# Attention scores from two fp16 parts of q and k and one matmul each, instead of three bf16 parts and two matmuls

**Trace summary.** How to read it: one execution, slowest core, us unless ns; L and a number is a source line. 1 busy time by engine, 2 the same in 40 slices (tenths; PEclk the granted TensorE clock), 3 DMA queues, 4 the chain that set the end, 5 groups by cost and what they waited for, 6 DMA issues and landing times. The chain is left out here.

```text
span 2445.4 us, 48663 instructions
## 1 busy us (share of the span) xinstructions
PE 1927.1 (79%) x12428; PEld 1055.3 (43%) x12557; DVE 1639.8 (67%) x4289; ACT 1103.5 (45%) x1792; POOL 1688.1 (69%) x1184
## 2 busy tenths in 40 slices
PE   7969999999999999999957739956777777310797
PEld 3423333333333333333336628843444444200697
DVE  5757777777777777777737754426888888660353
ACT  6734555555555545555535515522444444212243
POOL 3437888888888888888847753348788886217465
PEclk9978999999999999999975559978899999655899
DMA  6863222221222222122113324340000000122332
GB/s 192 274 217 111 69 61 60 69 67 54 68 67 60 62 69 66 55 69 67 40 59 104 119 83 126 125 156 25 18 17 20 20 19 9 39 56 103 86 103 66
DMA packets 159713, 192.86 MB, mean 79 GB/s; under 512 B 28793, under 2 KB 113792, under 8 KB 159648
## 3 DMA queue, kind: packets, MB, share of 16 engines
q1 hardware_dynamic: 144384, 161.69, 21.7%
q0 software_dynamic: 13824, 29.43, 3.7%
q10 hardware_dynamic: 1440, 1.06, 0.1%
HBM read 110.48 MB, written 82.10 MB: 79 GB/s over the span
## 5 line engine op out<-in xcount | busy, mean ns | idle before, releaser
L612 DVE TENSOR_REDUCE halfmax<-p_m 128x1 f32<-128x512 f32 x1024 | 665.1, 680 | 247.7 <-PE p_m L500 228.3
L481 POOL TENSOR_TENSOR sum_p<-sum_p,probs 128x1024 f32<-128x1024 f32 x320 | 754.1, 2357 | 39.7 <-ACT probs L607 20.8
L607 ACT ACTIVATE probs<-p_s 128x1024 f32<-128x1024 f32 x512 | 522.3, 1025 | 483.7 <-PE p_s L525 413.6
L500 PE MATMUL p_m<-ka,qa 128*128 128x512 bf16 x992 | 384.7, 388 | 40.5 <-DMA vh<-v 19.1
L525 PE MATMUL p_s<-qb,kb 66*128 66x512 bf16 x1024 | 390.8, 382 | 15.3 <-ACT probs L607 9.6
L524 PE MATMUL p_s<-qa,ka 128*128 128x512 bf16 x927 | 353.6, 381 | 3.3 <-ACT probs L607 0.9
L532 PE MATMUL p_o<-probs,vh 128*32 128x256 f32 x4096 | 274.0, 385 | 0.0
L481 POOL TENSOR_TENSOR sum_p<-probs 128x1024 f32<-128x1024 f32 x64 | 150.3, 2348 | 138.1 <-ACT probs L607 138.1
L1503 PE MATMUL ln_p_cum<-ln_kv,c_tri 128*128 128x512 f32 (+1 forms) x384 | 175.2, 601 | 71.2 <-POOL ln_kv L1447 71.2
L500 PEld LDWEIGHTS p_m<-ka,qa 128*128 128x128 bf16 x1024 | 99.6, 97 | 243.7 <-DVE halfmax L612 149.9
L1161 ACT ACTIVATE e_h<-e_p_h,e_w 128x256 f32<-128x256 f32 x316 | 126.3, 474 | 169.8 <-PE e_p_h L1140 169.6
(11 more groups left out here) (282 smaller groups left out, 3063.6 us busy)
## 6 DMA issues: line engine op xcount, KB each, us to landing
qa<-q SPq DMA_DIRECT2D x128, 128.0 KB, 2.6
ka<-k SPq DMA_DIRECT2D x128, 128.0 KB, 2.8
e_xb<-xs SPq DMA_DIRECT2D x40, 257.0 KB, 2.7
e_xb<-xs SPq DMA_DIRECT2D x78, 128.0 KB, 2.0
ys<-e_y SPq DMA_DIRECT2D x78, 128.0 KB, 1.9
v<-pj_v SPq DMA_DIRECT2D x8, 1024.0 KB, 5.0
qb<-q SPq DMA_DIRECT2D x64, 128.0 KB, 2.8
kb<-k SPq DMA_DIRECT2D x64, 128.0 KB, 2.9
```

Of the source, the lines that this page charges most:

```text
L481: nc.gpsimd.tensor_tensor(sum_p[s % 2][:, :], (sum_p[s % 2] if n else probs[0])[:, :], probs[k][:, :], ALU.add).then_inc(sum_p_d, 1)
L500: nc.tensor.matmul(max_bank(s, n)[:, :], qa[s][:, (n // 2) * P:(n // 2 + 1) * P], ka[s][:, (n % 2) * HALF:(n % 2 + 1) * HALF], start=True, ...
L607: nc.scalar.activation(probs[k][:, :], p_s[k % 2][:, :], ACT.Exp, scale=SCALE).then_inc(probs_d, 1)
L612: nc.vector.reduce_max(halfmax[s % 2][:, n % 2, n // 2:n // 2 + 1], max_bank(s, n)[:, :], AX.X).then_inc(max_read, 1)
```

**Timings so far.**

| what | us |
|---|---|
| time, median of 3 runs (2445.51 to 2449.56) | 2447.26 |
| span of the profiled execution | 2445.4 |
| TensorE busy in it | 1927.1 (79%) |
| GpSimd busy | 1688.1 (69%) |
| VectorE busy | 1639.8 (67%) |
| ScalarE busy | 1103.5 (45%) |

**Task.**

```python
x = L0_attn_x
x = x + _L0_attn_ref(_layernorm(x, axis=-1), Wq, Wkv_down, Wk_up, Wv_up, Wo)
...
def _L0_attn_ref(x, Wq, Wkv_down, Wk_up, Wv_up, Wo):
    q = (x @ Wq.T).reshape(b, t, N_HEADS, HEAD_DIM)
    kv_latent = x @ Wkv_down.T
    k = (kv_latent @ Wk_up.T).reshape(b, t, N_HEADS, HEAD_DIM)
    v = (kv_latent @ Wv_up.T).reshape(b, t, N_HEADS, HEAD_DIM)
    scale = HEAD_DIM ** (-0.5)
    scores = jnp.einsum('bqhd,bkhd->bhqk', q, k) * scale
    attn = jax.nn.softmax(scores, axis=-1)
    out = jnp.einsum('bhqk,bkhd->bqhd', attn, v)
```

**Modification.** q and k become two fp16 parts each. So that these fit in fp16's range, bounds of the norms are worked out on chip from the weights before the first group (`weight_squares`, `bounds`, `scale_weights`), and Wq and Wk_up are multiplied by powers of two; the exponential's scale takes the product back out. The three products hi.hi, hi.lo and lo.hi lie below one another on 96 rows, with two more rows for the maxima, so that a score half is one matmul of 98 rows, and a maxima half one of 96. The middle part goes, with its copies on ScalarE and GpSimd's subtraction in the projection; a head has five loads instead of seven. GpSimd's sums for the denominators are as they were. Waits and names that follow from this are left out here.

```diff
...
-        hi, mid, lo = (sb(f"pj_{n}", [P, 4, GT], BF16) for n in ("hi", "mid", "lo"))
-        rest = sb("pj_rest", [P, 4, GT])
+        hi, lo = (sb(f"pj_{n}", [P, 4, GT], F16) for n in ("hi", "lo"))
...
-                    for part, plane, ready, sent in ((0, hi, hi_d, hi_out), (1, mid, mid_d, mid_out), (2, lo, lo_d, lo_out)):
-                        store(g, part, plane, ready, sent, 0, q3)
-                        store(g, (part + 1) % 3, plane, ready, sent, 1, k3)
+                    for s, dram in ((0, q2), (1, k2)):
+                        store(g, 0, hi, hi_d, hi_out, s, dram)
+                        store(g, 1, lo, lo_d, lo_out, s, dram)
...
             pe.wait_ge(w_in, 64)
-            groups(pe, iteration)
+            pe.wait_ge(squares_d, 3)
+            norms = p_v[:, :, :].rearrange("p t w -> p (t w)")
+            nc.tensor.matmul(norms[:, 0:HW0 + LR], c["ones"][:, :], squares[:, 0:HW0 + LR], start=True, stop=True)
+            nc.tensor.matmul(norms[:, 512:512 + HW0], c["ones"][0:LR, :], squares[0:LR, HW0 + LR:2 * HW0 + LR],
+                             start=True, stop=True).then_inc(norms_d, 1)
+            for g in (-2, -1):
+                iteration((g // 2, g % 2))
+            pe.wait_ge(scaled_d, 2)
+            groups(pe, iteration, 0)
...
-            def middle(g, s):
-                n = number(g)
-                act.wait_ge(rest_d, 2 * n + s + 1)
-                from_first(act, mid_out, n * 64)
-                nc.scalar.copy(mid[:, 2 * s:2 * s + 2, :], rest[:, 2 * s:2 * s + 2, :]).then_inc(mid_d, 1)
...
+            act.wait_ge(bounds_d, 4)
+            nc.scalar.activation(bound[:, 0:2], bound[:, 0:2], ACT.Sqrt).then_inc(bound_root, 1)
...
-                from_first(dve, lo_d, 2 * n + s - 1)
+                from_first(dve, lo_out, n * 64)
                 cols = slice(2 * s, 2 * s + 2)
-                nc.vector.tensor_tensor(rest[:, cols, :], p_qk[:, cols, :], hi[:, cols, :], ALU.subtract).then_inc(rest_d, 1)
+                nc.vector.tensor_tensor(lo[:, cols, :], p_qk[:, cols, :], hi[:, cols, :], ALU.subtract).then_inc(lo_d, 1)
+
+            def weight_squares():
+
+                dve.wait_ge(w_in, 64)
+                nc.vector.tensor_tensor(squares[:, 0:HW0], wq[:, :], wq[:, :], ALU.mult).then_inc(squares_d, 1)
...
+            def bounds():
+
+                norms = p_v[:, :, :].rearrange("p t w -> p (t w)")
+                dve.wait_ge(norms_d, 1)
+                nc.vector.tensor_reduce(bound[:, 0:1], norms[:, 0:HW0], AX.X, ALU.max).then_inc(bounds_d, 1)
...
+            def scale_weights():
...
+                dve.wait_ge(bound_root, 1)
+                step(nc.vector.reciprocal(power[:, :], bound[:, 0:2]))
+                step(nc.vector.tensor_scalar(power[:, :].bitcast(I32), power[:, :].bitcast(I32), 0x7F800000, None, ALU.bitwise_and))
+                step(nc.vector.tensor_scalar(power[:, :], power[:, :], F16_BOUND, None, ALU.mult))
+                nc.vector.tensor_scalar(wq[:, :], wq[:, :], power[:, 0:1], None, ALU.mult).then_inc(scaled_d, 1)
+                nc.vector.tensor_scalar(wku[:, :], wku[:, :], power[0:LR, 1:2], None, ALU.mult).then_inc(scaled_d, 1)
...
-            groups(dve, iteration)
-
-        @block.gpsimd
...
-                        nc.gpsimd.tensor_tensor(lo[:, cols, :], rest[:, cols, :], mid[:, cols, :], ALU.subtract).then_inc(lo_d, 1)
...
+            weight_squares()
+            bounds()
+            iteration((-1, 0))
+            iteration((-1, 1))
+            scale_weights()
+            groups(dve, iteration, 0)
...
-        KB = 2 * DH0 + 2
+        KA, KB = 3 * DH0, 3 * DH0 + 2
         Q = T // 4
-        qa = [sb(f"qa{s}", [P, T], BF16) for s in range(SLOTS)]
-        ka = [sb(f"ka{s}", [P, T], BF16) for s in range(SLOTS)]
-        qb = [sb(f"qb{s}", [KB, T], BF16) for s in range(SLOTS)]
-        kb = [sb(f"kb{s}", [KB, T], BF16) for s in range(SLOTS)]
+        qa = [sb(f"qa{s}", [KB, T], F16) for s in range(SLOTS)]
+        ka = [sb(f"ka{s}", [KB, T], F16) for s in range(SLOTS)]
...
-            nc.tensor.matmul(max_bank(s, n)[:, :], qa[s][:, (n // 2) * P:(n // 2 + 1) * P],
-                             ka[s][:, (n % 2) * HALF:(n % 2 + 1) * HALF], start=True, stop=True).then_inc(max_scores, 1)
+            nc.tensor.matmul(max_bank(s, n)[:, :], qa[s][0:KA, (n // 2) * P:(n // 2 + 1) * P],
+                             ka[s][0:KA, (n % 2) * HALF:(n % 2 + 1) * HALF], start=True, stop=True).then_inc(max_scores, 1)
...
-            nc.tensor.matmul(p_s[k % 2][:, q], ka[s][:, cols], qa[s][:, q], start=True, stop=False)
-            mm = nc.tensor.matmul(p_s[k % 2][:, q], kb[s][:, cols], qb[s][:, q], start=False, stop=True)
+            mm = nc.tensor.matmul(p_s[k % 2][:, q], ka[s][:, cols], qa[s][:, q], start=True, stop=True)
...
-                        nc.scalar.activation(probs[k][:, :], p_s[k % 2][:, :], ACT.Exp, scale=SCALE).then_inc(probs_d, 1)
+                        nc.scalar.activation(probs[k][:, :], p_s[k % 2][:, :], ACT.Exp, scale=ESCALE[:, 0:1]).then_inc(probs_d, 1)
...
```

More of the change, by code:

```diff
@@ L40 @@
 SCALE = float(DH0) ** -0.5
+F16_BOUND = 2.0 ** 12
+MAX_UNIT = 2.0 ** 14
 H1, DH1 = 16, 8
@@ L113, in _, with project @@
             pool.wait_ge(done, 4)
-def project(nc, c, X, x_in, w, q3, k3, v0):
+def project(nc, c, X, x_in, w, q2, k2, v0, ESCALE):
     with ExitStack() as ctx:
@@ L131, in project @@
         lat = sb("pj_lat", [LR, GT])
-        hi, mid, lo = (sb(f"pj_{n}", [P, 4, GT], BF16) for n in ("hi", "mid", "lo"))
-        rest = sb("pj_rest", [P, 4, GT])
+        hi, lo = (sb(f"pj_{n}", [P, 4, GT], F16) for n in ("hi", "lo"))
+        squares, bound = sb("pj_squares", [P, 2 * HW0 + LR]), sb("pj_bound", [P, 3])
+        power = sb("pj_power", [P, 2])
         vs = sb("pj_v", [P, H0, KT, DH0])
@@ L140, in project @@
         (w_in, stats_d, var_d, root_d, rstd_d, xn_d, pxT_d, xT_d, plat_d, lat_d, pqk_d, hi_d,
-         rest_d, mid_d, lo_d, pv_d, v_d, hi_out, mid_out, lo_out, v_out, passed) = (
+         lo_d, pv_d, v_d, hi_out, lo_out, v_out, passed, squares_d, norms_d, bounds_d, bound_root, scaled_d) = (
             sem(n) for n in ("w_in", "stats", "var", "root", "rstd", "xn", "pxT", "xT",
-                             "plat", "lat", "pqk", "hi_d", "rest_d", "mid_d", "lo_d", "pv",
-                             "v_d", "hi_out", "mid_out", "lo_out", "v_out", "passed"))
+                             "plat", "lat", "pqk", "hi_d", "lo_d", "pv",
+                             "v_d", "hi_out", "lo_out", "v_out", "passed", "squares", "norms", "bounds",
+                             "bound_root", "scaled"))
         x_arrived = [sem(f"x_in{i}") for i in range(2)]
@@ L162, in from_first, with groups @@
                 eng.wait_ge(sem, value)
-        def groups(eng, iteration):
-            for g in range(-2, 2):
+        def groups(eng, iteration, first=-2):
+            for g in range(first, 2):
                 iteration((g // 2, g % 2))
@@ L207, in _ @@
             sp.wait_ge(hi_out, GROUPS * 64)
-            sp.wait_ge(mid_out, GROUPS * 64)
             sp.wait_ge(lo_out, GROUPS * 64)
@@ L227, in iteration @@
                     nc.tensor.matmul(p_lat[0:LR, :], wd[:, :], xT[:, :], start=True, stop=True).then_inc(plat_d, 1)
-                    from_first(pe, rest_d, 2 * n - 1)
+                    from_first(pe, lo_d, 2 * n - 1)
                     for cc in range(2):
@@ L232, in iteration @@
                     pe.wait_ge(lat_d, n + 1)
-                    from_first(pe, rest_d, 2 * n)
+                    from_first(pe, lo_d, 2 * n)
                     for cc in range(2):
@@ L285, in iteration @@
                     nc.scalar.copy(xT[:, :], p_xT[:, :]).then_inc(xT_d, 1)
-                if exists(g):
-                    middle(g, 0)
                 if exists(after(g, 2)):
                     normalise(after(g, 2))
-                if exists(g):
-                    middle(g, 1)
+            act.wait_ge(bounds_d, 4)
+            nc.scalar.activation(bound[:, 0:2], bound[:, 0:2], ACT.Sqrt).then_inc(bound_root, 1)
             groups(act, iteration)
@@ L323, in remainder @@
                 dve.wait_ge(hi_d, 2 * n + s + 1)
-                from_first(dve, lo_d, 2 * n + s - 1)
+                from_first(dve, lo_out, n * 64)
                 cols = slice(2 * s, 2 * s + 2)
-                nc.vector.tensor_tensor(rest[:, cols, :], p_qk[:, cols, :], hi[:, cols, :], ALU.subtract).then_inc(rest_d, 1)
+                nc.vector.tensor_tensor(lo[:, cols, :], p_qk[:, cols, :], hi[:, cols, :], ALU.subtract).then_inc(lo_d, 1)
+            def weight_squares():
+                dve.wait_ge(w_in, 64)
+                nc.vector.tensor_tensor(squares[:, 0:HW0], wq[:, :], wq[:, :], ALU.mult).then_inc(squares_d, 1)
+                nc.vector.tensor_tensor(squares[:, HW0:HW0 + LR], wd[:, :], wd[:, :], ALU.mult).then_inc(squares_d, 1)
+                nc.vector.tensor_tensor(squares[0:LR, HW0 + LR:2 * HW0 + LR], wku[:, :], wku[:, :],
```

(61 more changed lines are left out.)

**Effect.** Faster: a run takes 3.7% less time than it did.

The kernel took 2357.45 us (median of 4 runs, 2352.36 to 2359.01) against 2448.11 us for the kernel before (median of 4): a ratio of 0.9628, 95% interval 0.9611 to 0.9645, or 91 us less. The prediction was 2398 us, with a range that reached down to 2355: the direction was right, the gain was almost twice the one forecast, and the time lies 2.5 us inside the lower end of the range.

The account below looks back on a forecast made before the run. The prediction took TensorE in lockstep with VectorE to bound the heads, and TensorE's own work the projection after the change; -38 - 16 + 6 = -48 us gave 2398 us, range 2355 to 2420.

Parts of the forecast that it names:

- The sum of the prediction: Whole kernel: -38 us in the heads, -16 in the projection, +6 for the scales, -48 us in all.
- most of the 3.5 us a head would turn into waiting: Attention heads: 16 matmuls go, 3.5 us of TensorE a head; most not on the path, leaving 0.6 us gain a head.
- three of a head's four blocks would gain 0.2 us each and the one with VectorE full nothing: Attention heads: first reduction starts 0.22 us earlier in three blocks, the third gains nothing; 0.6 us a head.
- the term was sized at 38 us: Attention heads: 0.6 us a head, 15.8 instead of 16.4 us, over 64 heads, 38 us less.
- GpSimd's sums would stay below the head: Attention heads: six sums of 2.36 us, 14.1 us, stay below a head of 15.8 us.
- the projection would gain 16 us and pay 6 for the scales: Projection: 1 us of about 9 a group saved, 16 us less; the scale search before the first group costs 6.
- TensorE might be granted a lower clock for its gaps, at a price of 80 us: Attention heads: one head in eight at half speed adds about 80 us, giving 2477 us; chance of slower 0.04.

**Why the direction was right and the gain twice as large.**

The main cause of the gain is the second matmul of each score half: with that matmul alone put back, on row counts like those it had, the changed kernel took 2429.0 us instead of 2357.5, and a head 16.47 us instead of 15.31, where the kernel before had 16.46. The other 19 us are mainly the projection, which now stores two parts instead of three: with a third store put back alone the kernel took 2374.5 us, 17 us more. The sum of the prediction was 43 us short on the gain, and only the low end of its range took that in.

**That most of the 3.5 us a head would turn into waiting: right.** Sixteen matmuls at 0.22 us went from TensorE in each head, and 1.15 us of time. The prediction named the two PSUM banks of the maxima and VectorE's reductions as what holds the rest. From 600 to 1000 us the waits of a maxima's weight load for a reduction (total, times, longest; an earlier matmul can still be running in them) were, before and after:

```profile
PEld p_m L500 <- DVE halfmax L612: 52.1, 171, 0.6
```

```profile
PEld p_m L531 <- DVE halfmax L644: 124.5, 208, 1.2
```

With the reductions cut to half the columns the head fell to 14.5 us; with GpSimd's sums cut to half the columns instead, it stayed at 15.31 to the hundredth. After the change VectorE's reductions, in turn with TensorE's maxima, hold the head, and not GpSimd, although GpSimd is the engine with the higher busy share (91.5% of the stretch from 600 to 800 us, VectorE 81.8%).

**That three of a head's four blocks would gain 0.2 us each and the one with VectorE full nothing: the shape was right, the size was not.** This is the step that failed. The four blocks of a head, in TensorE's order from the one with the turn of the maxima, took 5.10, 3.72, 3.92 and 3.72 us before and 4.67, 3.32, 4.00 and 3.31 after: three gained 0.40 to 0.43 instead of 0.2, and the full one gained nothing (it lost 0.08). The prediction kept, behind each pair of reductions, the 0.2 us that the profile before showed between the pair's end and the fourth maxima matmul, as if that were the time a reduction's signal takes. In fact TensorE was still busy then. The pair ended at 808.89 + 1.34 = 810.23 and the weight load of the maxima half started at 810.29, but two matmuls of scores had to start first:

```profile
810.00 0.38 PE L524 MATMUL p_s<-qa,ka 128*128 128x512 bf16 x1
...
810.22 0.38 PE L525 MATMUL p_s<-qb,kb 66*128 66x512 bf16 x1
```

The matmul at 810.43 was the first free place: the twelfth matmul of a block that began at 808.03, and eleven at 0.217 are 2.39. So the matmuls were the limit of that block, and the reductions a close second, 0.15 us behind. After the change the same pair ends at 814.24 and the matmul starts at 814.29, 0.05 us later. The 0.40 us are 0.21 from the earlier first reduction, as forecast, 0.14 to 0.15 from the signal that takes 0.05 and not 0.2, and 0.05 from a pair that took 1.29 instead of 1.34.

The number was in the trace before, where nothing else stood in the way, at the start of the heads, when TensorE makes only maxima. From the timeline of the kernel before:

```profile
165.37 1.29 DVE L612 TENSOR_REDUCE halfmax<-p_m 128x1 f32<-128x512 f32 x2 [17.10 <-remote]
...
166.71 1.03 PE L500 MATMUL p_m<-ka,qa 128*128 128x512 bf16 x2 [0.96 <-DVE halfmax L612]
```

The pair ends at 166.66, and the matmul that waited for it starts at 166.71, with 0.96 us of idle time before it. That is a signal's time: 0.05 us. Over 64 heads the term was sized at 38 us; the heads from first to last gave about 71.

**That GpSimd's sums would stay below the head: right, but close.** The forecast was 14.1 us of sums in a head of 15.8; with their gaps they take 14.5, and the head 15.3. With the reductions halved every denominator waited for its sum, and the head stopped at 14.5; with reductions and sums both halved it went to 13.4. At the very end, where no maxima are made any more, GpSimd did set the pace: the halved sums took 10.7 us off between the last maxima matmul and the last matmul of the heads, and none between the first maxima matmul and the last.

**That the projection would gain 16 us and pay 6 for the scales: both right, and one term was left out.** A group went from 8.3 (forecast as about 9) to 7.3 us, 15 us over fifteen, and the first group's copy of v came 6.8 us later (5.1 to 6.8 in the runs with the same projection). TensorE's own work then bounds the groups, as forecast: it is busy 20.00 of every 20 us from 20 to 120 us, where it was busy 16.5 to 19.9. What was left out is the drain: from the last group's copy of v to the first weight load of the heads it was 17.7 us and is 11.4. Of these 6.3 us, 4.6 lie before the last store of the projection was issued: it came 5.9 us after that copy and now comes 1.3 after it. Another 1.7 lie in the first head's loads, which are five instead of seven. Together the projection and its drain gave 14.4 us, where 10 were forecast.

With the third store back and nothing else, the groups were at 8.4 us again, with ScalarE's copies waiting for their buffer, although the copies and subtractions that went had not come back: the stores are enough to hold the groups at the old length. What the copies and subtractions would do by themselves was not run. Of the 4.6 us in the drain the third store is half: with it back, the last store came 3.6 us after the copy of v. In the kernel before, the last store also stood behind one that waited for GpSimd's last subtraction (147.71 to 151.91 us). Part of the groups' length is the clock: the granted clock was 1.00 in each 20 us from 20 to 140 us after the change, 0.83 in one of them before (80 to 100) and in two with the third store (60 to 80, 100 to 120), partly the lower level, 1.2 GHz, each time after TensorE had stood idle for 0.8 to 2.0 us at a time. How much of the 1 us a group that is was not separated.

**That TensorE might be granted a lower clock for its gaps, at a price of 80 us: it was not.** The granted clock is 1.00 in all stretches from 200 to 1100 us after the change, with TensorE busy 180 of every 200 us.

**What to carry to other kernels.**

A wait in a profile is the signal's own time only where the waiting engine was idle; where it was working through its queue, the gap between producer and consumer is the consumer's backlog, and it goes with the work that is taken out. Before a matmul is removed from a stream that alternates with another engine's reads, place both engines' work of one block on a line, find which comes last and by how much, and take the time of a signal from a stretch where the consumer had nothing else to do. When the removed work also fed a store, count the drain behind the last group, with the loads that follow it, as well as the groups.

**What the runs showed of the hardware that was not expected.**

Matmuls of 64 and 34 rows between matmuls of 96 rows cost much more than their places. With a second matmul of 34 rows put behind a first one of 64, starts that follow one another were 0.22 to 0.23 us apart from a 64-row to a 34-row one, as among the matmuls of 66 to 128 rows in the other kernels (0.22), but 0.31 to 0.33 wherever the stream passed between these and a 96-row one, and there the weight load was not started under the matmul before it. With two such passages for each score half a head took 19.5 us, against 16.47 with 96 and 66 rows, and 2648 us against 2429 in all. Part of that is the clock: the granted clock from 600 to 1000 us was 0.97 on average, and in the 4 us from 806 us 0.63, partly the lower of the two levels, 1.2 instead of 2.4 GHz, after a block in which TensorE had passed between the two kinds around every score half; there sixteen products with v took 1.94 us instead of 1.07. How much of the 3 us a head is clock and how much is passages was not separated. The Trainium skill, "TensorEngine Tiling (Array Packing)", section "Tiling Modes", under "Key Properties", states: "Changing tiling mode (not just tile) drains the TensorE". It lists 64 rows as a mode of its own beside 128; the trace fits that, with 0.09 to 0.10 us more for each passage, but it does not show which mode a matmul ran in.

The exponential over 128 x 1024 took 1025 ns with its scale as a constant, and 1113 with the scale read from a column of memory, in every kernel that has the change: 88 ns, or 0.7 us of ScalarE a head, which has the room. The Trainium skill, "ScalarE: Activation LUTs", section "What ACT_TABLE_LOAD costs", gives about 93 ns for each operand of 128 x 1 that an activation reads by pointer; the traces agree, at 88. No run changed the scale alone.
